# Layer 0's norm, queries and first scores between the units of the context projection, and the row of maxima by DMA

**Trace summary.** One profiled execution on the slowest core, in us unless ns is written; L12 is line 12 of the kernel. 1 busy time (PEld: TensorE's weight loads), 2 busy tenths in 40 slices (PEclk: granted clock), 3 DMA queues, 4 the chain that ended last, 5 costly groups with the idle time before them and its releaser, 6 DMA issues. The chain is left out here.

```text
span 3954.0 us, 46465 instructions
## 1 busy us (share of the span) xinstructions
PE 3667.2 (93%) x18156; PEld 2357.4 (60%) x18156; DVE 2522.7 (64%) x3446; ACT 1894.5 (48%) x1950; POOL 1744.6 (44%) x760
## 2 busy tenths in 40 slices
PE   8999999699999999977796999999999887799997
PEld 6888888455555555432674455555554366588886
DVE  3222222287777777537695877777776465699997
ACT  2111111145555555632584455555555321577775
POOL 0110001048889989814000389999889320100000
PEclk9999999879999999986798699999999999799999
DMA  7444454613332333100697233333331100799996
GB/s 255 166 163 167 151 179 160 186 55 92 86 86 73 84 87 86 36 23 9 258 368 226 69 86 86 74 85 93 86 86 38 49 1 17 280 369 382 369 377 253
DMA packets 194890, 572.78 MB, mean 145 GB/s; under 512 B 23888, under 2 KB 89456, under 8 KB 143088
## 3 DMA queue, kind: packets, MB, share of 16 engines
q1 hardware_dynamic: 155888, 496.39, 38.5%
q10 hardware_dynamic: 36864, 67.13, 4.5%
q0 software_dynamic: 1920, 6.29, 0.5%
HBM read 449.66 MB, written 120.06 MB: 144 GB/s over the span
## 5 line engine op out<-in xcount | busy, mean ns | idle before, releaser
L615 DVE TENSOR_REDUCE maxima<-psum 128x1 f32<-128x512 f32 x2048 | 1287.9, 684 | 393.5 <-PE psum L486 390.1
L583 ACT ACTIVATE pt<-psum 128x1024 f32<-128x1024 f32 x1024 | 1016.1, 1026 | 751.7 <-PE psum L494 746.0
L597 POOL TENSOR_TENSOR exp_sums<-pt 128x1024 f32<-128x1024 f32 x342 | 818.3, 2393 | 394.7 <-ACT pt L583 249.8
L486 PE MATMUL psum<-ks,first_q 96*128 96x512 f32 x2048 | 815.6, 458 | 42.1 <-DMA first_q<-q_parts 42.0
L600 POOL TENSOR_TENSOR exp_sums<-exp_sums,pt 128x1024 f32<-128x1024 f32 x310 | 737.3, 2378 | 44.5
L486 PEld LDWEIGHTS psum<-ks,first_q 96*128 96x128 f32 x2048 | 401.3, 196 | 486.6 <-DVE maxima L615 344.4
L506 PE MATMUL psum<-pt,vs 128*32 128x512 f32 x4096 | 674.3, 598 | 4.0 <-DVE head_rows L625 2.4
L510 PE MATMUL psum<-exp_sums,constants 128*32 128x512 f32 x1408 | 670.1, 598 | 0.0
L494 PE MATMUL psum<-qs,ks 97*128 97x512 f32 x2048 | 647.8, 399 | 13.0 <-ACT pt L583 13.0
L1303 DVE TENSOR_TENSOR moe_cut<-moe_raw,moe_cut 128x2048 fp32r<-128x2048 f32 x244 | 557.3, 2291 | 56.6 <-ACT moe_cut L1245 51.6
L1245 ACT CAST moe_cut<-moe_raw 128x2048 fp32r<-128x2048 f32 x244 | 467.3, 1922 | 64.4 <-PE psum L97 64.2
(11 more groups left out here) (316 smaller groups left out, 4603.2 us busy)
## 6 DMA issues: line engine op xcount, KB each, us to landing
moe_raw<-in_moe_w SPq DMA_DIRECT2D x244, 1024.0 KB, 7.7
ks<-k_parts SPq DMA_DIRECT2D x384, 256.0 KB, 4.7
k_parts<-kparts ACTq DMA_DIRECT2D x256, 256.0 KB, 2.5
v_heads<-vrow SPq DMA_DIRECT2D x32, 1024.0 KB, 5.7
vs<-v_heads SPq DMA_DIRECT2D x32, 1024.0 KB, 5.3
cx<-in_ctx SPq DMA_DIRECT2D x16, 1024.0 KB, 8.9
first_q<-q_parts SPq DMA_DIRECT2D x96, 64.0 KB, 4.1
qs<-q_parts SPq DMA_DIRECT2D x96, 64.0 KB, 4.8
```

The costliest lines, as they stand in the source:

```text
L486: pe.matmul(bank[b], self.first_q[s][:, t * P:(t + 1) * P], ks[s][0:3 * DH, keys:keys + CHUNK], start=True, stop=True).then_inc(*self.firs ...
L583: act.activation(self.pt[:, self.slot(h, b) + i:self.slot(h, b) + i + 2, :], self.c.psum[:, at:at + 2, :], ACT.Exp).then_inc(*self.exp.up())
L597: engine.tensor_tensor(to, self.pt[:, slot:slot + R, :], self.pt[:, slot + R:slot + 2 * R, :], ALU.add).then_inc(*signal.up())
L615: dve.tensor_reduce(self.maxima[:, h % 2, i % TT, i // TT:i // TT + 1], bank[b], X, ALU.max).then_inc(*self.first_read.up())
```

**Old kernel.**

| what | us |
|---|---|
| time before, median of 3 (lowest to highest) | 3959.54 (3958.59 to 3960.44) |
| the profiled execution: its time / its span | 3955.32 / 3954.0 |
| TensorE busy | 3667.2 (93%) |
| VectorE busy | 2522.7 (64%) |
| ScalarE busy | 1894.5 (48%) |
| GpSimd busy | 1744.6 (44%) |
| maxima: VectorE reductions, both layers (x2048) | 1287.9 |
| first-pass products on TensorE (x2048) | 815.6 |

**Computes.**

```python
def cross_attention(x, ctx, Wq, bq, Wk, bk, Wv, bv, Wo, bo):     # once in each layer
    q = heads(layernorm(x) @ Wq + bq)                            # 16 x 512 x 32
    k, v = heads(ctx @ Wk + bk), heads(ctx @ Wv + bv)            # 16 x 8192 x 32
    a = softmax(q @ k.T / sqrt(32))
    return x + merge(a @ v) @ Wo + bo

x = cross_attention(x, ctx, ...layer 0...)
x = x + scan(layernorm(x));        x = x + experts(layernorm(x))
x = cross_attention(x, ctx, ...layer 1...)
x = x + delta_rule(layernorm(x));  x = x + experts(layernorm(x))
```

**Patch.** The projection goes through all 16 chunks for layer 0, then again through all 16 for layer 1 (each chunk is loaded and split twice, 32 in all); the weights of one layer stand in SBUF at a time. Key units use two PSUM banks and two pairs of SBUF buffers in turn, value units two banks; before it was four each. Of the four banks left over, three hold first scores, and the four serve norm and queries.
At the numbers in `BESIDE` (of 256 units) parts of layer 0's attention stand behind a unit: statistics, rows, transposes, queries, the row of ones, and from unit 152 one first-pass product and its reduction behind each unit, 76 in all. Layer 0's first keys and values are loaded at chunk 16 of 32.
In both layers the maxima's row is made by DMA: VectorE negates the 128 x 4 column, and four transfers of 128 numbers each write it into the 97th row. The keys of a head stand in four tensors instead of one; the second head's last three quarters are loaded after the attention's barrier, and its row of ones is written between the exponentials of head 0. Layer 1 keeps its norm and queries as a stage of its own.

```diff
     ORDER = (("k", 0), ("v", 0), ("k", 1), ("v", 1))
-    def __init__(self, c, A, S, x, const):
-        self.c, self.A, self.S, self.x, self.const = c, A, S, x, const
+    UNITS = 2 * KD
+    CHUNKS = 2 * NCHUNK
+    K_BANK, V_BANK = 3, 5
+    SPARE_BANKS = (0, 1, 2, 7)
+    BESIDE = {"statistics": 9, "root": 10, "rows": 12, "turn": 16, "columns": 17, "query": (24, 28, 32, 36),
+              "ones": (136, 138, 140, 142), "first": 152}
+    STORE_QUERIES = {4: (0, 1), 5: (2, 3)}
+    LOAD_QUERIES, LOAD_KEYS, SEND_ROW = 6, NCHUNK, 28
...
     def loads_and_stores(self, sp):
-        A, S = self.A, self.S
-        def load_chunk(n):
-            if n:
-                sp.wait_ge(*self.ctx_low.at(n))
+        A, S, a = self.A, self.S, self.attention
+        def load_chunk(m):
...
+            if m:
+                sp.wait_ge(*self.ctx_low.at(m))
...
         sp.dma_start(self.const[:], A["constants"]).then_inc(*self.x_in.up())
         sp.dma_start(self.x[:], A["x"].rearrange("(t p) d -> p t d", p=P)).then_inc(*self.x_in.up())
+        a.load_query_weights(sp)
         sp.wait_ge(*self.zeroed.at(1))
         for t in range(TILES1):
             sp.dma_start(S["x_slots"][t * P:(t + 1) * P, :], self.nothing[:]).then_inc(*self.zeros_out.up())
         for t in range(TT):
             sp.dma_start(S["y_slots"][(EXPERTS + t) * P:(EXPERTS + t + 1) * P, :], self.nothing[:]).then_inc(*self.zeros_out.up())
...
+    def on_pe(self, pe):
+        w, cparts, bank, a = self.w, self.cparts, self.c.bank, self.attention
+        def beside(i):
+            if i == self.BESIDE["turn"]:
+                a.norm.on_pe(pe)
+            if i in self.BESIDE["query"]:
+                a.query_on_pe(pe, self.BESIDE["query"].index(i))
+            if 0 <= i - self.BESIDE["first"] < a.EARLY:
+                a.first_on_pe(pe, i - self.BESIDE["first"])
+        for m in range(self.CHUNKS):
+            l, n = divmod(m, NCHUNK)
+            u = m % 2
+            pe.wait_ge(*self.ctx_low.at(m + 1))
+            if n == 0:
+                pe.wait_ge(*self.w_low.at(1 + 2 * l))
+            for b in range(KD):
+                unit = m * KD + b
+                if unit > 1:
+                    pe.wait_ge(*self.k_low.at(unit - 1))
+                for k in range(KD):
+                    last = product(pe, bank[self.K_BANK + b % 2], [p[:, k, b * P:(b + 1) * P] for p in w["k"]], [cparts[:, u, p, k, :] for p in range(2)], k == 0, k == KD - 1)
+                last.then_inc(*self.k_made.up())
+                beside(m * self.UNITS + b)
+            if n == 0:
+                pe.wait_ge(*self.w_low.at(2 + 2 * l))
+            for t in range(CHUNK // P):
+                unit = m * KD + t
+                if unit > 1:
+                    pe.wait_ge(*self.v_added.at(unit - 1))
+                for k in range(KD):
+                    last = product(pe, bank[self.V_BANK + t % 2], [cparts[:, u, p, k, t * P:(t + 1) * P] for p in range(2)], [p[:, k, :] for p in w["v"]], k == 0, k == KD - 1)
+                last.then_inc(*self.v_made.up())
+                beside(m * self.UNITS + KD + t)
...
+    def on_act(self, act):
+        a = self.attention
+        def split_weights(i):
             act.wait_ge(*self.w_in[i].at(1))
-            act.copy(self.w[n][0][:, l], self.raw[:, i % 2]).then_inc(*self.w_high.up())
-            if i == 0:
-                split_chunk(0)
+            if i == 2:
+                act.wait_ge(*self.k_made.at(NCHUNK * KD))
+            if i == 3:
+                act.wait_ge(*self.v_made.at(NCHUNK * KD))
+            act.copy(self.w[self.ORDER[i][0]][0][:], self.raw[:, i % 2]).then_inc(*self.w_high.up())
+        def split_chunk(m):
+            act.wait_ge(*self.ctx_in.at(m + 1))
+            if m > 1:
+                act.wait_ge(*self.v_made.at((m - 1) * KD))
+            act.copy(self.cparts[:, m % 2, 0], self.cx[:]).then_inc(*self.ctx_high.up())
+        def beside(i):
+            if i == self.BESIDE["root"]:
+                a.norm.root_on_act(act)
+            if i == self.BESIDE["columns"]:
+                a.norm.columns_on_act(act)
+            if i in self.BESIDE["ones"]:
+                for s in a.q_out:
+                    act.wait_ge(*s.at(KD))
+                a.ones_on_act(act, 0, self.BESIDE["ones"].index(i))
+        split_weights(0)
+        split_chunk(0)
+        split_weights(1)
         act.wait_ge(*self.bias_in.at(4))
...
-    def lows_and_values(self, dve):
+        for m in range(self.CHUNKS):
+            l, n = divmod(m, NCHUNK)
+            for b in range(KD):
+                unit = m * KD + b
+                act.wait_ge(*self.k_made.at(unit + 1))
+                if unit > 1:
+                    act.wait_ge(*self.k_out[b % 2].at(2 * (unit // 2)))
+                act.activation(self.kparts[:, b % 2, 0, :], self.c.bank[self.K_BANK + b % 2], ACT.Identity, bias=self.bk[:, l, b:b + 1]).then_inc(*self.k_high.up())
+                if m == NCHUNK and b == 0:
+                    split_weights(3)
+                act.wait_ge(*self.k_high.at(unit + 1))
+                act.wait_ge(*self.k_low.at(unit + 1))
+                for part in range(2):
+                    act.dma_start(self.S["k"][l, part, b * P:(b + 1) * P, n * CHUNK:(n + 1) * CHUNK], self.kparts[:, b % 2, part, :].bitcast(F32)).then_inc(*self.k_out[b % 2].up())
+                beside(m * self.UNITS + b)
+            if m + 1 == NCHUNK:
+                split_weights(2)
+            if m + 1 < self.CHUNKS:
+                split_chunk(m + 1)
+            for t in range(CHUNK // P):
+                beside(m * self.UNITS + KD + t)
+    def on_dve(self, dve):
+        a = self.attention
+        def split_weights(i):
+            n = self.ORDER[i][0]
+            dve.wait_ge(*self.w_high.at(i + 1))
+            dve.tensor_tensor(self.w[n][1][:], self.raw[:, i % 2], self.w[n][0][:].bitcast(F32), ALU.subtract).then_inc(*self.w_low.up())
+        def beside(i):
+            if i == self.BESIDE["statistics"]:
+                dve.wait_ge(*self.x_in.at(2))
+                a.norm.statistics_on_dve(dve)
+            if i == self.BESIDE["rows"]:
+                a.norm.rows_on_dve(dve)
+            if i - 1 in self.BESIDE["query"]:
+                a.query_on_dve(dve, self.BESIDE["query"].index(i - 1))
+            if 0 <= i - self.BESIDE["first"] < a.EARLY:
+                a.first_on_dve(dve, i - self.BESIDE["first"])
         dve.memset(self.nothing[:], 0.0).then_inc(*self.zeroed.up())
-        for i, (n, l) in enumerate(self.ORDER):
-            dve.wait_ge(*self.w_high.at(i + 1))
-            dve.tensor_tensor(self.w[n][1][:, l], self.raw[:, i % 2], self.w[n][0][:, l].bitcast(F32), ALU.subtract).then_inc(*self.w_low.up())
+        split_weights(0)
+        split_weights(1)
         dve.wait_ge(*self.bias_in.at(4))
...
+        for m in range(self.CHUNKS):
+            l, n = divmod(m, NCHUNK)
+            for b in range(KD):
+                dve.wait_ge(*self.k_high.at(m * KD + b + 1))
+                dve.scalar_tensor_tensor(self.kparts[:, b % 2, 1, :], self.c.bank[self.K_BANK + b % 2], self.bk[:, l, b:b + 1], self.kparts[:, b % 2, 0, :].bitcast(F32), ALU.add, ALU.subtract).then_inc(*self.k_low.up())
+                if m == NCHUNK and b == 0:
+                    split_weights(3)
+                beside(m * self.UNITS + b)
+            if m + 1 == NCHUNK:
+                split_weights(2)
+            if m:
+                dve.wait_ge(*self.v_out.at(m))
+            for t in range(CHUNK // P):
+                dve.wait_ge(*self.v_made.at(m * KD + t + 1))
+                dve.tensor_tensor(self.vrow[:, :, t, :], self.c.bank[self.V_BANK + t % 2].rearrange("p (h d) -> p h d", h=HEADS), self.bv[:, l, :].rearrange("p (h d) -> p h d", h=HEADS), ALU.add).then_inc(*self.v_added.up())
+                beside(m * self.UNITS + KD + t)
...
     def on_act(self, act):
+        self.root_on_act(act)
+        self.columns_on_act(act)
+    def root_on_act(self, act):
         act.wait_ge(*self.stat.at(2 * TT + 1))
         act.activation(self.std[:, :, 1], self.std[:, :, 0], ACT.Sqrt).then_inc(*self.root.up())
+    def columns_on_act(self, act):
         for k in range(KD):
             act.wait_ge(*self.turned.at(k + 1))
-            act.copy(self.cols[:, k, :], self.c.bank[k]).then_inc(*self.col.up())
...
+    def hold(self, st):
+        c, l = self.c, self.l
+        self.stack = st
+        self.ks = [[], [c.sb(st, f"ks{l}_1_0", [self.KROWS, self.PART], F32R)]]
+        self.vs = [c.sb(st, f"vs{l}_0", [P, KT, DH])]
+        self.qs = [c.sb(st, f"qs{l}_0", [self.KROWS, TOK], F32R)]
...
+        self.neg_max = c.sb(st, f"neg_max{l}", [P, 2, TT], F32R)
...
+    def hold_keys(self):
+        self.ks[0] = [self.c.sb(self.stack, f"ks{self.l}_0_{part}", [self.KROWS, self.PART], F32R) for part in range(self.PARTS)]
...
+    def hold_queries(self, st, banks, room):
+        c, l = self.c, self.l
+        self.norm = Normalize(c, st, self.x, f"ln_a{l}", banks)
```

(139 more changed lines are left out.)

264 lines of the change are left out of this document (110 added, 154 removed).

**Predicted.** TensorE was taken to bound the projection and both attention stages, starving between them. The terms 52 - 10 + 25 + 7 gave a gain of 74 us, so 3886 us, range 3850 to 3918.

**Outcome.** Run time stayed within half a per cent, down by 0.48%.

| kernel | median us (lowest to highest) | ratio to before, 95% interval |
|---|---|---|
| before | 3959.99 (3958.59 to 3961.3) | 1 |
| changed | 3938.73 (3937.03 to 3941.68) | 0.9952 (0.994 to 0.9965) |

The change gains 21 us, where 74 were forecast ("before" is the median of four executions here, of three in the table further up).

A forecast was written before the change was run, and what follows sets the result against it.

The forecast's parts named there:

- The empty stretch: Between layer 0's projection and second pass: 98.8 us, less 35.6 for work still done and 11 for a tail, gains 52 us.
- the work that TensorE must still do: Moved between projection units: transposes 3.67 us, queries 14.00 us, 76 first scores 17.9 us; together 35.6 us.
- a tail: After the projection: last evictions and barrier, 6 us before, and the second head's keys landing, 4.7 us; put at 11 us.
- The projection's own loss: In the projection: context loaded, cast and split twice as often, key banks and buffers four to two; costs 10 us.
- just in time: In a 22.4 us projection chunk: cast and split end near 21 us, and a store landing in 2.5 us also suffices.
- The row of maxima: In all 32 heads: the row leaves TensorE and VectorE, saving about 0.8 us a head, 25 us in all.
- The row's transfer hidden: In the heads: the row's transfer, sent some ten tiles, or 9 us, ahead of its use, should be hidden.
- Layer 1's lead-in: Before layer 1's attention: nine key loads fewer are issued ahead of its queries, a gain of 7 us.

**Why the prediction was wrong.**

**The outcome and its main cause.** The kernel became 21 us faster, not 74. The change emptied a stretch of 98.8 us between projection and second pass, and the second pass still began only 5.9 us earlier, because the projection became 85.8 us longer, of which only 33.4 us are the work moved into it. The rest, 52.3 us, was lost (57.2 now against 4.9 before; 41 of the 57 are waits of TensorE, and its clock falls behind the long ones). Run with nothing moved into it, the new projection alone made the kernel 18.3 us slower than before. The largest single cause is that the buffers for outgoing keys went from four pairs to two: evictions then waited 166 us for stores to land, and with four pairs put back, and nothing else, the kernel took 3914.41 us, 21 us better than as changed (24.6 by the profiles), and the projection ended at 800.2 us instead of 824.2. With two pairs, the queue's order mended brought that end only to 814.8. With four pairs and the order of the queue and of the weight split mended as well it ended at 772.2 us, with 5.2 us lost, so that buffers (24 us) and order (28 us) make up the whole loss. The forecast named the buffers and sized them with everything else in the projection at 10 us. The direction was right, by a small part of what was forecast.

**The empty stretch: right.** The forecast took the 98.8 us, subtracted 35.6 us for the work that TensorE must still do and 11 us for a tail (last evictions, barrier, the second head's keys), and got 52 us. The moved work takes 33.4 us (the transposes run at full clock here, 1.91 us for 3.67; the first scores take 17.9 us, as forecast, though 76 times 0.233 is 17.7). The tail is 7.05 us from the last projection matmul to the second pass, and head 0 takes 5.3 us longer, with keys still landing (a wait of 1.69 us) and the clock rising later (0.54 in its first 10 us, against 0.72 before): 12.4 for 11. That gives 53.0 us.

**The projection's own loss, put at 10 us: this is the step that failed.** It measured 52.3 us (57.2 lost, against 4.9 before). The forecast judged that the split of the next chunk ends just in time and that a store landing in 2.5 us is just in time too, and then took "just in time" by medians to be nearly free. Four things showed what it costs.
- The store's median was 2.5 us in the kernel before, but its longest landing was 8.4 us, and with two pairs a buffer can be wanted again 4.0 us after its store is issued (15.0 us or more before). An eviction held for a store holds the cast behind it on ScalarE, that the split on GpSimd, and that TensorE at the chunk's end; such chunks take up to 1.4 us over their 22.4. With four pairs, chunks 5 to 14 took 22.40 us each.
- The second context chunk was issued behind 19 zero stores, at about the same moment as before, and was needed 19 us sooner. The order of the queue was in the listing, and the issue times could be read from the old trace; the forecast looked only at the steady state. Loaded ahead of the zeros, that chunk took 23.57 us instead of 40.58.
- Chunks 15 and 16, with the change of weights in mid-stream and the loads of the first keys, cost 16.4 us. They were not in the sum. With four pairs and nothing else they cost 2.3 us (and chunk 18 2.8 us more than it did).
- While only two pairs of buffers stood, moving transfers about gave back little: with the second chunk loaded first and the zero stores in later chunks, half of the 17 us won in chunk 1 was lost again behind it, and spread key loads gave nothing. With this order, the weights' split moved and the sign turned in the reduction, four pairs of buffers instead of two were worth 47 us (3915.14 to 3868.05 us). The longest landing, 13.3 us, is that of a key store that ScalarE issued at 442.2 us, while SyncE was issuing its 15 key loads (440.1 to 448.3). The Trainium skill, DMA: Bandwidth & Descriptors, section "Issuing engines are not separate DMA queues", says that transfers issued from different engines end up on the same 16 DMA engines and interleave. This trace agrees.

**The row of maxima, put at 25 us: wrong in size too, 5.9 us measured** (0.2 us a head, by heads 2 to 16 of each layer). The matmuls' worth was put at 0.8 us a head, and that is what their removal gave where nothing else stood in the way. What the forecast left out is that VectorE does not get rid of the negation: its new form takes 0.17 us where GpSimd is idle and 1.69 us in the heads, where it ends as GpSimd's addition does. With the sign turned inside the reduction the kernel took 3916.89 us and the heads became 0.7 to 0.8 us shorter than before the change; with a second reduction in place of that instruction it took 3920.42. The Trainium skill, Advanced Engine Details and Errata, section "Mode Summary", says that GpSimd instructions and VectorE instructions in a mode with two SBUF ports block each other, and that such a mode needs, among other things, source and destination in SBUF. The runs agree on this instruction (1.69 us, against 157 ns for a reduction with the same operands, and 0.70 us for the old negation, which read PSUM); which mode it ran in no trace shows.

**The row's transfer hidden: right.** Four small transfers land in 2.0 us each (median). They have landed some 6 us ahead of the head's first second-pass product, 3 us at the least; no wait of TensorE for them is in the trace.

**Layer 1's lead-in, put at 7 us: 11.4 measured.** TensorE waited 10.5 us for the queries instead of 20.9, with nine key loads fewer ahead of them.

The parts add up: 53.0 - 52.3 + 5.9 + 11.4, less about 1.4 us between the attention stages that has no known cause, is 16.6 us, the difference of the spans.

**What to carry to other kernels.**

When a change halves the number of buffers of an outgoing transfer, compare the time to reuse with the longest landing in the trace, not with the median, and follow what stands behind the blocked eviction on the same engine; here two more pairs of 4 KB a partition each were worth 21 us alone and 47 us with the queue in order. When a stage's period is halved, every one-time transfer queued ahead of its second step has to be looked at again, at the start and wherever a burst is added. And a moved gain has two sides: ask of the stage that receives the work how much slack it had, by each of its waits.

**What the runs showed of the hardware.**

- A VectorE tensor_scalar on 128 x 4 numbers, from SBUF to SBUF, took 1.69 us (median of 32) and ended with GpSimd's instruction in the 30 heads in which GpSimd was adding 128 x 1024 tiles; in the other two it took 0.17 us. A reduction from SBUF to SBUF in its place took 0.16 to 0.22 us beside the same additions.
- A long stall here cost more than its length, as the clock fell behind it: chunk 15 waited 3.59 us and took 7.1 us over its 22.4 (mean granted clock 0.88 from 405 to 434.5 us), chunk 1 waited 16.15 us, and 18.2 us were lost. Stalls of about 1 us at the chunks' ends left the granted clock at 1.00.
- The transfer engines were 0.98 busy for 25 us, with key stores landing after up to 18 us, and TensorE was busy 23.64 us of it, with four pairs of buffers. With two pairs, 0.96 came with 7.17 us of waiting and 9.3 us of lost time in one chunk; putting the two pairs back, alone, brought that chunk to 22.63 us and the next but one to 26.61.
